# One tile of a projection at a time between score products, with parts of the splitting moved to GpSimd and ScalarE, in a gated attention block with experts

## The chip, the cores and the metric

The kernel runs on one core of a Trainium2 chip. The metric is the device time of one execution in microseconds (us); the time before is the median of three executions. The core's engines are TensorE (PE in the rows; PEld is its weight load), VectorE (DVE), ScalarE (ACT), GpSimd (POOL) and SyncE (SP), which issues most transfers. Each engine takes its instructions in the order in which they stand; waits on semaphores join the engines.

## The reference

Four batches of 512 tokens with 256 channels. Cross attention over a context, added to x with a gate, then a block with rotated self attention, a shared net and routed experts, added with a second gate. The part that matters here:

```python
q = (query @ wq.T + bq).reshape(B, L, H, Dh).transpose(0, 2, 1, 3)   # cross; k and v alike, from ctx
scores = jnp.einsum('bhld,bhsd->bhls', q, k) / scale
attn = jax.nn.softmax(scores, axis=-1)
...
q = (src @ Wq).reshape(Bb, Tt, H, DH).transpose(0, 2, 1, 3)          # self
k = (src @ Wk_c @ Wk).reshape(Bb, Tt, H, DH).transpose(0, 2, 1, 3)
v = (src @ Wv_c @ Wv).reshape(Bb, Tt, H, DH).transpose(0, 2, 1, 3)
q = _apply_rope(q, sin, cos)
k = _apply_rope(k, sin, cos)
attn = jnp.einsum('bhqd,bhkd->bhqk', q, k) / np.sqrt(DH).astype(np.float32)
attn = jax.nn.softmax(attn, axis=-1)
sa = jnp.einsum('bhqk,bhkd->bhqd', attn, v)
sa = sa.transpose(0, 2, 1, 3).reshape(Bb, Tt, C) @ Wo
x = _rmsnorm(src + sa, norm1_w)
```

There are 16 heads of 16 channels. Each query row's softmax needs the row's maximum.

## The kernel before

There are eight attention instances: cross attention of batches 0 to 3, then self attention of batches 0 to 3 (`INST`). Instance n is worked off in 64 steps, 16 for each of four groups of four heads. A step s of a group:

- TensorE makes one transposed score product (L1496, one bank of 512 columns), and at odd steps a pair of maximum products (L1448) that belongs to the pair `LEAD` = 12 pairs, that is 24 steps, further on. After every fourth step it makes the value product (L1476). At step 8 it turns the heads of the group before (L1464), at step 9 the maxima of the next group (L1456).
- ScalarE makes the exponential of each score tile (L807), at step 4 it copies the value result (L714), at step 9 it copies the turned maxima (L719), which two small transfers bring to their rows at step 11.
- VectorE takes the row maximum of each pair (L1023) and at step 8 divides the heads (L1041, L1042). After the eighth maximum of a group it splits the maxima in two parts (L1028, L1029).

Queries and keys are split into three bf16 parts, written to scratch in HBM by SyncE and loaded again as stacks of 96 rows, so that one bf16 product does the work of six. An instance's stack is wanted 24 steps ahead of its first step, because the maxima run ahead.

Each instance also needs a projection. Its tiles (`OWNER` lists them and who empties each: A for ScalarE, V for VectorE) are, for cross attention, two turned tiles of x, two of the context, two query, two key and two value tiles; for self attention two turned tiles, two query tiles (even and odd channels of the rotation), the compressed keys and values, two key and two value tiles. The products are in float32 and pass the array four times. They lie in the same three banks (`SCORE_BANKS`) as the score tiles and the turned maxima. All of these are numbered in one list (`SLOTS`); tile k lies in bank k modulo 3, and `take` lets TensorE start it only when tile k-3 has been emptied. The maximum products and the turned heads have a ring of their own, of two pairs of banks.

`HOOKS` says at which instance, group and step each engine does its share of the next projection: statistics of the rows at step 11 of group 0 (VectorE L927, then small operations on GpSimd), the normalisation at steps 3 and 5 of group 1 (ScalarE L734), and all ten or nine tiles in a row behind step 7 of group 1. The first two projections stand ahead of the loop. For a self instance VectorE multiplies each tile with cosine and sine (L979, L980, L982, L984), adds the halves (L987), makes the first bf16 part (L989), and for the keys the rest (L948); ScalarE makes the second parts (L749) and GpSimd the third (L593). Behind a self instance its output product ("fa": two turned tiles, two product tiles added to the rows at L1004, then row statistics) stands behind step 13 of group 0 of the next.

After the loop follow the shared net, the router and the experts, which are not touched.

## Time and profile before

| | us |
|---|---|
| median of three executions | 829.46 |
| lowest, highest | 829.08, 833.57 |
| the profiled execution itself | 827.23 |
| its span in the trace | 825.4 |
| TensorE busy | 753.1 (91%) |
| VectorE busy | 538.3 (65%) |
| ScalarE busy | 415.4 (50%) |
| GpSimd busy | 194.1 (24%) |

Busy times are shares of the whole span, which has a start, the loop and an end with other limits, so a stage has to be read by itself. Matmuls are pipelined and the durations of single ones overlap: what one costs is read from the starts of neighbours. The bracket at the end of a row is the engine's idle time just ahead and who ended it.

### The profile page before, as it was taken

The numbers are of one execution on the slowest core, as the hardware profiler recorded it, in microseconds if no ns is written. First come the engines' busy times: TensorE is split into PE (matmuls) and PEld (weight loads), VectorE is DVE, ScalarE is ACT, GpSimd is POOL, SyncE is SP. The second block draws the span as 40 slices with busy tenths as digits, with TensorE's granted clock in tenths as the row PEclk, the third lists the DMA queues.
The fourth block names the chain that finished last, engine by engine and source line by source line (L and its number), as shares of the span: only waits on it lengthen the run. The fifth ranks groups of instructions, "written<-read, shape, count | busy, mean of one in ns | idle before, by whom it ended". The sixth has DMA issues, their size and how long they took to land.

```text
span 825.4 us, 10579 instructions
## 1 busy us (share of the span) xinstructions
PE 753.1 (91%) x3606; PEld 344.9 (42%) x3606; DVE 538.3 (65%) x801; ACT 415.4 (50%) x760; POOL 194.1 (24%) x338
## 2 busy tenths in 40 slices
PE   3979999999998899799799879998999999979993
PEld 2522334234333223234323423423744756448883
DVE  3487884884887887888788688771447222442663
ACT  2626777777775676586477457676111122212000
POOL 2440112312312312302210230100102774000553
PEclk9968999999999999899999999999999999999997
DMA  6491241541630540531252053105100447000010
GB/s 198 142 266 41 73 121 56 164 128 49 168 104 33 160 103 1 157 77 37 76 143 52 1 164 74 33 2 167 38 0 34 164 154 253 15 0 2 33 39 33
DMA packets 51573, 73.33 MB, mean 89 GB/s; under 512 B 7232, under 2 KB 42560, under 8 KB 51520
## 3 DMA queue, kind: packets, MB, share of 16 engines
q1 hardware_dynamic: 47936, 63.93, 26.9%
q0 software_dynamic: 3072, 8.46, 2.8%
q8 instruction: 30, 0.49, 0.2%
q10 hardware_dynamic: 512, 0.26, 0.1%
q14 instruction: 23, 0.19, 0.1%
HBM read 45.04 MB, written 27.33 MB: 88 GB/s over the span
## 4 chain that ended last, share of the span: by engine, by line
PE 65%; DVE 14%; ACT 5%; DMA 5%; POOL 4%; issue 4%; SPq 1%; ACTq 0%; DVEq 0%; POOLq 0%
PE ps L1358 29%; PE ps L1476 11%; PE ps L1496 11%; PE ps L1448 10%; DVE negm L1023 5%; PE ps L1353 2%; POOL scrf L668 2%; DVE qk L948 2%; DMA w<-scrk 2%; ACT hS L807 2%; ACT rows L734 1%; DVE bst L927 1%; PE ps L1464 1%; DMA scrk<-mix 1%; PE ps L1456 1%
## 5 line engine op out<-in xcount | busy, mean ns | idle before, releaser
L1023 DVE TENSOR_REDUCE negm<-ps 128x2 f32<-128x1024 f32 x256 | 301.7, 1221 | 46.5 <-PE ps L1448 41.8
L807 ACT ACTIVATE hS<-ps 128x512 f32<-128x512 f32 x512 | 274.5, 599 | 102.5 <-PE ps L1496 100.9
L1448 PE MATMUL ps<-w 96*128 96x512 bf16 x512 | 160.1, 396 | 17.5 <-DVE hS L1042 11.3
L1496 PE MATMUL ps<-w 98*128 98x512 bf16 x512 | 163.4, 390 | 5.5 <-ACT hS L807 3.0
L1476 PE MATMUL ps<-hS,mix 128*17 128x512 f32 x1024 | 138.2, 612 | 0.2
L1496 PEld LDWEIGHTS ps<-w 98*128 98x128 bf16 x512 | 40.4, 98 | 161.2 <-ACT hS L807 83.6
L1448 PEld LDWEIGHTS ps<-w 96*128 96x128 bf16 x512 | 48.5, 100 | 77.0 <-DVE negm L1023 16.2
L1214 DVE SCALAR_TENSOR_TENSOR ctxs<-qk,ps 128x512 f32<-128x512 f32 x32 | 22.0, 687 | 71.7 <-ACT qk L841 71.2
L1358 PE MATMUL ps<-w,hS 128*128 x256 | 57.3, 387 | 4.5 <-issue 4.5
L841 ACT ACTIVATE qk<-ps 128x512 f32<-128x512 f32 x32 | 19.1, 597 | 82.5 <-PE ps L1358 78.6
L1358 PEld LDWEIGHTS ps<-w,hS 128*128 128x128 f32 x256 | 49.8, 195 | 12.3 <-issue 5.3
L571 POOL TENSOR_TENSOR mdif<-bst 128x4 f32<-128x4 f32 x12 | 2.5, 205 | 202.0 <-DVEq L892 202.0
L603 POOL TENSOR_SCALAR hS<-hS,tg 128x256 f32<-128x256 f32 x16 | 14.8, 926 | 149.4 <-DVEq L1046 148.7
L948 DVE TENSOR_TENSOR qk<-qk,mix 128x1024 f32<-128x1024 f32 x9 | 17.8, 1977 | 36.7 <-ACT mix L745 36.0
L1476 PEld LDWEIGHTS ps<-hS,mix 128*17 128x17 f32 x1024 | 17.1, 95 | 55.3 <-ACT hS L807 26.8
L593 POOL TENSOR_TENSOR mix<-qk,mix 128x1024 bf16<-128x1024 f32 x14 | 30.2, 2156 | 29.4 <-ACT mix L749 29.2
L589 POOL TENSOR_TENSOR qk<-qk,mix 128x1024 f32<-128x1024 f32 x7 | 14.9, 2128 | 83.1 <-DVEq L990 49.1
L1358 PE MATMUL ps<-cT,fin 128*128 128x512 f32 x64 | 28.6, 595 | 0.7 <-ACT cT L834 0.7
L1217 DVE SCALAR_TENSOR_TENSOR hS<-ctxs,ps 128x512 f32<-128x512 f32 x32 | 22.0, 687 | 10.4 <-PE ps L1358 10.1
L1358 PE MATMUL ps<-rope_sb,fin 128*128 128x512 f32 x64 | 28.2, 593 | 0.0
L1358 PE MATMUL ps<-wT,fin 128*128 128x512 f32 x64 | 28.1, 592 | 0.0
L1358 PE MATMUL ps<-fout,hS 128*128 128x256 f32 x128 | 28.1, 379 | 0.0
(208 smaller groups left out, 872.9 us busy)
## 6 DMA issues: line engine op xcount, KB each, us to landing
w<-scrq SPq DMA_DIRECT2D x32, 384.0 KB, 3.9
scrq<-mix SPq DMA_DIRECT2D x16, 384.0 KB, 3.3
scrk<-mix SPq DMA_DIRECT2D x24, 256.0 KB, 2.2
scrq<-mix SPq DMA_DIRECT2D x24, 256.0 KB, 2.7
w<-scrk SPq DMA_DIRECT2D x32, 192.0 KB, 4.3
w<-scrk SPq DMA_DIRECT2D x32, 128.0 KB, 4.3
w<-in_L_ffn_W_experts_dram SPq DMA_DIRECT2D x8, 512.0 KB, 7.9
mix<-scrf SPq DMA_DIRECT2D x4, 528.0 KB, 6.3
```

Of the source, the lines that this page charges most:

```text
L593: link(pool.tensor_tensor(parts[X][:, 2], qk[X][:], parts[X][:, 1], ALU.subtract))
L668: pool.indirect_dma_start(dst[:], bass.IndirectOffsetOnAxis(ap=place[:, tile:tile + 1], axis=0), source, None).then_inc(done, 16)
L807: nc.scalar.activation(prob[:, kt % PROB_SLOTS, s % HG, :], slot_bank(("unit", u)), ACT.Exp, scale=SC).then_inc(s_exp, 1)
L841: nc.scalar.activation(th[k % 4], end_full(f"{name}{b}", 2 * p), ACT.Tanh, scale=0.5).then_inc(s_th, 1)
L948: link(V.tensor_tensor(qk[X][:], qk[X][:], parts[X][:, 0], ALU.subtract))
L1023: V.tensor_reduce(negm[:, gi % 2, 2 * t2:2 * t2 + 2, h], ps[:, bank:bank + 2, :], AX.X, ALU.max, negate=True).then_inc(s_re, 1)
L1214: V.scalar_tensor_tensor(out=uu[:, k % 2, :], in0=th[k % 4], scalar=1.0, in1=end_full(f"{name}{b}", 2 * p), op0=ALU.add, op1=ALU.mult).the ...
L1217: V.scalar_tensor_tensor(out=hS[:, b * TT:(b + 1) * TT, p, :], in0=uu[:, k % 2, :].rearrange("p (t j) -> p t j", t=TT), scalar=0.5, in1=en ...
L1358: last = MM(o, w, r, start=(j == 0), stop=(j == len(terms) - 1))
L1448: last = MM(ps[:, bank + t, :], qs[0:STK, g, h, tt * P:(tt + 1) * P], ks[0:STK, g, h, :], start=True, stop=True)
L1476: last = MM(ps[32 * h:32 * h + VM, 6, :], vp[n % 2][:, kt, g * HG + h, :], prob[:, kk % PROB_SLOTS, h, :], start=(kt == 0), stop=(kt == TT ...
L1496: MM(take(("unit", u)), ks[:, g, h, kt * P:(kt + 1) * P], qs[:, g, h, :], start=True, stop=True).then_inc(s_sT, 1)
```

## The change

Nothing that is computed changes. What moves:

- The hooks are now counted in steps from the boundary between instances (negative ones lie in the instance before), and each tile, each emptying and each step of the splitting has a place of its own. The statistics move to step -26, the normalisation to -18 and -16. A cross projection's ten tiles stand behind steps -10, -9, -8, -7, -5, -3, -1, 1, 4 and 6; a self projection's nine behind -10, -9, -6, -4, -2, 0, 1, 4 and 6, the compressed tile now ahead of the queries. The output product's four stand behind 18, 19, 22 and 24. Each is emptied one or two steps later, behind that step's exponential or row maximum.
- The rotation's sum goes from VectorE to GpSimd, the first part of a self instance from VectorE to ScalarE, the rest of the keys from VectorE to GpSimd.
- SyncE issues the loads of context 2 and of x 2 and 3 ahead of stack 1, and that of context 3 behind it.

```diff
+    def hook(n, step, *what):
+        a = n * UNITS + step
+        HOOKS.setdefault((a // UNITS, a // STEPS % NG, a % STEPS), []).append(what)
...
+    SELF_STEPS = [("tile", 0, -10), ("tile", 1, -9), ("tile", 4, -6), ("tile", 2, -4), ("tile", 3, -2), ("tile", 5, 0),
...
+                  ("empty", 0, -9), ("empty", 1, -8), ("empty", 4, -5), ("empty", 2, -3), ("empty", 3, -1), ("empty", 5, 1),
+                  ("empty", 6, 3), ("empty", 7, 5), ("empty", 8, 7),
...
-        for stage_, m_ in HOOKS.get((n_, g_, s_), []):
-            if stage_ in ("proj", "fa"):
-                take_stage(stage_, m_)
+        for what_, m_, i_ in HOOKS.get((n_, g_, s_), []):
+            if what_ in ("tile", "fatile"):
+                SLOTS.append(("proj" if what_ == "tile" else "fa", m_, i_))
...
             stack(0)
-            stack(1)
             next_ctx(2)
             load_x(2)
             load_x(3)
+            stack(1)
+            next_ctx(3)
             for n in range(2, NI):
                 stack(n)
                 if n - 2 < N_LATE:
                     d_, s_ = late[n - 2]
                     sp.dma_start(d_, s_).then_inc(s_wl, 16)
-                if INST[n] == ("c", 2):
-                    next_ctx(3)
 
...
+            def rotated_sum(m, X):
+                pool.wait_ge(s_rot[X], SELF_NO[m])
+                link(pool.tensor_tensor(qk[X][:], qk[X][:], rb[X], ALU.add))
+                pool.sem_inc(s_sum[X], 1)
+
+            def rest(m, X):
+                pool.wait_ge(s_p0[X], m + 1)
+                link(pool.tensor_tensor(qk[X][:], qk[X][:], parts[X][:, 0], ALU.subtract))
+                pool.sem_inc(s_r0[X], 1)
+
+            def third_part(m, X):
+                pool.wait_ge(s_p1[X], m + 1)
+                link(pool.tensor_tensor(parts[X][:, 2], qk[X][:], parts[X][:, 1], ALU.subtract))
+                pool.sem_inc(s_spl[X], 1)
...
-            def first_part(m, X, key):
-                act.wait_ge(s_ta, EMPTIED[key][1])
+            def first_part(m, X):
+                if INST[m][0] == "c":
+                    act.wait_ge(s_ta, EMPTIED["proj", m, 5 + 2 * X][1])
+                else:
+                    act.wait_ge(s_sum[X], SELF_NO[m])
                 ge(act, s_scr[X], m * SCR[X])
                 nc.scalar.activation(parts[X][:, 0], qk[X][:], ACT.Copy).then_inc(s_p0[X], 1)
...
-            def rotate(m, X):
...
-                link(V.tensor_tensor(qk[X][:], qk[X][:], rb[X], ALU.add))
-                ge(dve, s_scr[X], m * SCR[X])
-                link(V.tensor_copy(parts[X][:, 0], qk[X][:]))
-                dve.sem_inc(s_p0[X], 1)
...
+            def rotate(m, X, half):
+                t = 2 + 3 * X + half
+                if half == 0:
+                    ge(dve, s_spl[X], m)
+                    e = full(("proj", m, t))
+                    mark(V.tensor_tensor(qk[X][:, 0, :], e, rope_sb[:, 0, :], ALU.mult))
+                    V.tensor_tensor(qk[X][:, 1, :], e, rope_sb[:, 1, :], ALU.mult).then_inc(s_tv, 1)
+                else:
+                    o = full(("proj", m, t))
+                    mark(V.scalar_tensor_tensor(out=rb[X][:, 0, :], in0=o, scalar=-1.0, in1=rope_sb[:, 1, :],
+                                                op0=ALU.mult, op1=ALU.mult))
+                    V.tensor_tensor(rb[X][:, 1, :], o, rope_sb[:, 0, :], ALU.mult).then_inc(s_tv, 1)
+                    dve.wait_ge(s_tv, EMPTIED["proj", m, t][1])
+                    ready(s_rot[X])
...
+                            if what == "tile":
+                                (cross_tile if INST[m][0] == "c" else self_tile)(m, i)
+                            elif what == "fatile":
+                                self_output(m, i)
...
+                            elif what == "empty" and OWNER[INST[m][0]][i] == "A":
+                                (cross_tile if INST[m][0] == "c" else self_tile)(m, i)
+                            elif what == "part0":
+                                first_part(m, i)
+                            elif what == "part1":
+                                second_part(m, i)
```

The order of the instructions at three places. In the rows `w` names the stacks, `ps` the PSUM banks, `hS` and `mix` the exponentials and values, `rows` the normalised x.

TensorE, projection of the first self instance, before (L1496 is a score product, L1409 and L1413 are the key and value tiles):

```order
L1476 MATMUL ps<-hS,mix 17x512 x4
L1353 MATMUL ps<-identf,rows 128x128 x8
L1358 MATMUL ps<-nT,fq 128x512 x4
L1358 MATMUL ps<-nT,fkvc 128x512 x2
L1409 MATMUL ps<-cT,fkv 128x512 x2
L1413 MATMUL ps<-fkv,cT 128x256 x4
L1496 MATMUL ps<-w 128x512
```

and now, from the score product of step -4 to tile 5 (L1545 is the score product, L1497 the maximum products, L1525 the value product, L1407 with `fq` the queries):

```order
L1545 MATMUL ps<-w 128x512
L1407 MATMUL ps<-nT,fq 128x512 x2
L1545 MATMUL ps<-w 128x512
L1497 MATMUL ps<-w 128x512 x2
L1545 MATMUL ps<-w 128x512
L1407 MATMUL ps<-nT,fq 128x512 x2
L1545 MATMUL ps<-w 128x512
L1497 MATMUL ps<-w 128x512 x2
L1525 MATMUL ps<-hS,mix 17x512 x4
L1545 MATMUL ps<-w 128x512
L1458 MATMUL ps<-cT,fkv 128x512
```

The tiles that stood in one row now have score, maximum and value products between them.

VectorE in the same projection, before, from the key rotation on:

```order
L979 TENSOR_TENSOR qk<-ps,rope_sb 128x512
L980 TENSOR_TENSOR qk<-ps,rope_sb 128x512
L982 SCALAR_TENSOR_TENSOR hT<-ps,rope_sb 128x512
L984 TENSOR_TENSOR hT<-ps,rope_sb 128x512
L987 TENSOR_TENSOR qk<-qk,hT 128x1024
L989 CAST mix<-qk 128x1024
L948 TENSOR_TENSOR qk<-qk,mix 128x1024
L1041 RECIPROCAL rec<-ps 128x16
L1042 TENSOR_TENSOR hS<-ps,rec 128x4x64
```

and now, from the row maxima ahead of the first half rotation to the key's first half:

```order
L1070 TENSOR_REDUCE negm<-ps 128x2 x3
L1025 TENSOR_TENSOR qk<-ps,rope_sb 128x512
L1026 TENSOR_TENSOR qk<-ps,rope_sb 128x512
L1070 TENSOR_REDUCE negm<-ps 128x2
L1029 SCALAR_TENSOR_TENSOR hT<-ps,rope_sb 128x512
L1031 TENSOR_TENSOR hT<-ps,rope_sb 128x512
L1070 TENSOR_REDUCE negm<-ps 128x2
L1025 TENSOR_TENSOR qk<-ps,rope_sb 128x512
L1026 TENSOR_TENSOR qk<-ps,rope_sb 128x512
```

Each pair of rotation products has moved behind a row maximum (L1070), and the sum, the cast and the rest are gone from this engine.

TensorE, projection of cross instance 2, before (`cT,wT` keys, `wT,cT` values):

```order
L1353 MATMUL ps<-identf,rows 128x128 x8
L1353 MATMUL ps<-identf,ctxs 128x128 x8
L1358 MATMUL ps<-nT,wT 128x512 x4
L1358 MATMUL ps<-cT,wT 128x512 x4
L1358 MATMUL ps<-wT,cT 128x256 x8
L1496 MATMUL ps<-w 128x512
```

and now, from the second key tile to the second value tile:

```order
L1407 MATMUL ps<-cT,wT 128x512 x2
L1545 MATMUL ps<-w 128x512 x2
L1497 MATMUL ps<-w 128x512 x2
L1525 MATMUL ps<-hS,mix 17x512 x4
L1545 MATMUL ps<-w 128x512
L1407 MATMUL ps<-wT,cT 128x256 x4
L1545 MATMUL ps<-w 128x512
L1497 MATMUL ps<-w 128x512 x2
L1545 MATMUL ps<-w 128x512
L1407 MATMUL ps<-wT,cT 128x256 x4
```

The two value tiles have moved apart, with one pair of maximum products between them.

## Rows read from the trace of the kernel before

**Rows 1.** Stretches: from:to, length, busy (instructions) per engine, clock, DMA.
```profile
core 0: us, PE busy (x) PEld busy (x) DVE busy (x) ACT busy (x) POOL busy (x), PEclk, DMA share, GB/s
126.33:188.88 62.55, 61.72 (x337) 22.33 (x336) 45.80 (x58) 48.33 (x89) 15.86 (x22) 1.00 0.40 114
...
251.04:317.63 66.59, 60.45 (x321) 19.46 (x320) 54.86 (x66) 44.32 (x84) 15.78 (x21) 0.97 0.33 92
317.63:387.00 69.37, 62.50 (x328) 22.80 (x327) 54.87 (x66) 43.71 (x82) 10.40 (x15) 0.95 0.29 81
387.00:459.00 72.00, 64.88 (x345) 23.66 (x344) 59.32 (x75) 45.45 (x85) 12.09 (x24) 0.98 0.28 78
```

**Rows 2.** Timeline, no projection near: start, length, engine, line, operation [idle before].
```profile
211.59 0.60 PE L1448 MATMUL ps<-w 96*128 96x512 bf16 x2
...
212.11 1.05 PE L1476 MATMUL ps<-hS,mix 128*17 128x512 f32 x8
...
213.10 0.60 PE L1496 MATMUL ps<-w 98*128 98x512 bf16 x2
...
213.53 2.06 ACT L807 ACTIVATE hS<-ps 128x512 f32<-128x512 f32 x4 [0.76 <-PE ps L1496]
...
213.54 0.60 PE L1448 MATMUL ps<-w 96*128 96x512 bf16 x2
...
214.18 2.36 DVE L1023 TENSOR_REDUCE negm<-ps 128x2 f32<-128x1024 f32 x2 [0.46 <-PE ps L1448]
```

**Rows 3.** Timeline, heads and maxima turned, row statistics.
```profile
243.51 0.60 PE L1464 MATMUL ps<-identf,oT 128*128 128x128 f32 x4
...
244.69 0.39 PE L1456 MATMUL ps<-identb,m 128*8 128x128 bf16 x4
...
244.75 0.42 DVE L1042 TENSOR_TENSOR hS<-ps,rec 128x256 f32<-128x256 f32 x1
...
245.11 0.59 ACT L719 ACTIVATE mTs<-ps 8x512 bf16<-8x512 bf16 x1 [0.15 <-PE ps L1456]
...
247.59 1.40 DVE L927 BATCH_NORM_STATS2 bst<-xin 128x6 f32<-128x256 f32 x4
...
249.14 4.62 DVE L1023 TENSOR_REDUCE negm<-ps 128x2 f32<-128x1024 f32 x4
```

**Rows 4.** Timeline, TensorE in a self projection.
```profile
258.13 3.67 PE L1358 MATMUL ps<-nT,fq 128*128 128x512 f32 x8 [0.88 <-ACT nT L766]
...
264.30 0.66 PE L1409 MATMUL ps<-cT,fkv 64*128 64x512 f32 x1 [0.78 <-ACT cT L768]
...
266.84 1.13 PE L1413 MATMUL ps<-fkv,cT 64*128 64x256 f32 x4 [0.59 <-DVE qk L980]
...
268.04 0.39 PE L1496 MATMUL ps<-w 98*128 98x512 bf16 x1
...
274.10 1.03 PE L1448 MATMUL ps<-w 96*128 96x512 bf16 x2 [2.89 <-DVE hS L1042]
```

**Rows 5.** Timeline, VectorE in a self projection.
```profile
332.09 0.69 DVE L979 TENSOR_TENSOR qk<-ps,rope_sb 128x512 f32<-128x512 f32 x1 [0.31 <-PE ps L1413]
...
332.69 0.68 DVE L980 TENSOR_TENSOR qk<-ps,rope_sb 128x512 f32<-128x512 f32 x1
```

**Rows 6.** Timeline, a cross projection.
```profile
131.47 1.06 PE L1353 MATMUL ps<-identf,rows 128*128 128x128 f32 x8 [0.23 <-ACT rows L734]
...
137.08 0.69 ACT L759 ACTIVATE qk<-ps,bqk 128x512 f32<-128x512 f32 x1 [0.97 <-PE ps L1358]
...
143.77 1.42 DVE L966 TENSOR_TENSOR mix<-ps,bv_bc 128x256 f32<-128x256 f32 x4 [0.22 <-DVE qk L948]
```

**Rows 7.** Timeline, an output product of self attention.
```profile
383.68 3.69 PE L1358 MATMUL ps<-fo,nT 128*128 128x256 f32 x16 [0.83 <-ACT nT L788]
...
387.40 0.69 DVE L1004 TENSOR_TENSOR rows<-rows,ps 128x512 f32<-128x512 f32 x1 [1.04 <-PE ps L1358]
...
390.96 0.60 PE L1448 MATMUL ps<-w 96*128 96x512 bf16 x2 [0.34 <-DVE negm L1023]
```

More of the change, by code:

```diff
@@ new lines, in flamingo_block @@
+    CROSS_STEPS = [("tile", 0, -10), ("tile", 1, -9), ("tile", 2, -8), ("tile", 3, -7), ("tile", 4, -5), ("tile", 5, -3),
+                   ("tile", 6, -1), ("tile", 7, 1), ("tile", 8, 4), ("tile", 9, 6),
+                   ("empty", 0, -9), ("empty", 1, -8), ("empty", 2, -7), ("empty", 3, -6), ("empty", 4, -4), ("empty", 5, -2),
+                   ("part0", 0, -1), ("empty", 6, 0), ("empty", 7, 2), ("part0", 1, 3), ("part1", 0, 6), ("part1", 1, 10),
+                   ("empty", 8, 5), ("empty", 9, 7),
+                   ("rest", 0, 0), ("rest", 1, 4), ("part2", 0, 6), ("part2", 1, 10)]
@@ new lines, in flamingo_block @@
+    FA_STEPS = [("fatile", 0, 18), ("fatile", 1, 19), ("fatile", 2, 22), ("fatile", 3, 24),
+                ("faempty", 0, 19), ("faempty", 1, 20), ("faempty", 2, 24), ("faempty", 3, 26), ("fastats", 0, 26), ("nf", 0, 36)]
+    SELF_NO = {m: sum(k_ == "s" for k_, _ in INST[:m + 1]) for m in range(NI)}
+    for n in range(1, NI):
+        m = n + 1
+        if m < NI:
+            hook(n, -26, "stats", m, 0)
+            hook(n, -18, "norm", m, 0)
+            hook(n, -16, "norm", m, 1)
+            for what, i, step in (CROSS_STEPS if INST[m][0] == "c" else SELF_STEPS):
+                hook(n, step, what, m, i)
+        if INST[n - 1][0] == "s":
+            for what, i, step in FA_STEPS:
+                hook(n, step, what, INST[n - 1][1], i)
@@ L334, in flamingo_block @@
         s_spl = [sem(f"parts_ready{i}") for i in range(2)]
+        s_rot = [sem(f"rotation_ready{i}") for i in range(2)]
+        s_sum = [sem(f"rotated_sum{i}") for i in range(2)]
         s_bst = {n: sem(f"{n}_row_statistics") for n in NORMS}
@@ L657, in _ @@
                             add_heads(group_inst(gi - 1)[1], (gi - 1) % NG)
-                        for stage, m in HOOKS.get((n, g, s), []):
-                            if stage == "stats":
+                        for what, m, i in HOOKS.get((n, g, s), []):
+                            if what == "stats":
                                 stats(m)
-                            elif stage == "proj":
-                                split(m)
-                            elif stage == "fa":
+                            elif what == "sum":
+                                rotated_sum(m, i)
+                            elif what == "rest":
+                                rest(m, i)
+                            elif what == "part2":
+                                third_part(m, i)
+                            elif what == "fastats":
                                 row_scale(m, "y")
@@ L1004, in add_tile, with self_output, output_stats @@
                 return V.tensor_tensor(yy, yy, tile.rearrange("p (t n) -> p t n", t=2), ALU.add)
-            def self_output(b):
-                for h in range(TT // 2):
-                    add_tile(src[b], h, full(("fa", b, CT + h))).then_inc(s_tv, 1)
+            def self_output(b, t):
+                add_tile(src[b], t - CT, full(("fa", b, t))).then_inc(s_tv, 1)
+            def output_stats(b):
                 dve.wait_ge(s_tv, EMPTIED["fa", b, 3][1])
@@ L1068, in _ @@
                             heads_out(gi - 1)
[L1069 to L1070 removed]
+                        for what, m, i in HOOKS.get((n, g, s), []):
+                            if what == "stats":
                                 stats(m)
[L1072 to L1076 removed]
+                            elif what == "empty" and OWNER[INST[m][0]][i] == "V":
+                                empty(m, i)
+                            elif what == "faempty" and OWNER["fa"][i] == "V":
+                                self_output(m, i)
+                            elif what == "fastats":
+                                output_stats(m)
+                            elif what == "nf":
                                 norm_y(m)
```

131 lines of the change are left out of this document (49 added, 82 removed).

## Prediction

> **What bounds the kernel now.** I read the stretches first [rows 1]: TensorE is busy for 61.72 of 62.55 us where a cross projection lies, and for 60.45 of 66.59 us and 64.88 of 72.00 us where a self projection lies. So TensorE sets the time; the idle part is 0.83 us in a cross stretch and 6.1 to 7.1 us in a self stretch. Then the timeline between projections [rows 2] gives the metre of the loop. I call a score product S (0.22 us: two of them from 213.10 to 213.54), a pair of maximum products M (0.44), a value product V (0.08 after M's end, 211.59 to 212.11, then 0.99). Four steps are S, S M, S, S M V: 2.82 us. VectorE's row maximum R starts 0.63 after its M starts (213.54 to 214.18), repeats at 1.13 and ends after 1.22 [rows 2, 3]. ScalarE's exponential E starts 0.43 after S, repeats at 0.49 and lasts 0.60 (213.10, 213.53, four in 2.06). Two R in 2.82 us leave VectorE about 0.5 us: it is nearly full. Turning the heads (H, at 243.51) costs 0.44, which is what is left of the way to 244.69 without S, M and 0.08; the turned maxima (X, at 244.69) cost about 0.3 and reach ScalarE after 0.42; VectorE has done with the heads 1.66 after H starts (243.51 to 245.17) [rows 3].
>
> Last, the self burst itself [rows 4]: waits of 0.88, 0.78 and 0.59 us on the emptying of tiles and 2.89 us on VectorE, which first finishes the sum, the first part and the rest. After that wait the granted clock is at its lower level (1.2 GHz) for a while: the shares of 0.97, 0.95 and 0.98 (the next 72 us read 0.98 again) mean 2 x (0.03 x 66.59 + 0.05 x 69.37 + 0.02 x 72 + 0.02 x 72) = 16.7 us at half rate, at most 8.3 us of loss [rows 1].
>
> **What goes.** In the self stages VectorE loses sum, cast and rest. The 2.89 wait and the whole burst end; if nothing took their place, all 6.1 us per self stage would go.
>
> **What comes: the ring of three banks.** Tile k may start only when slot k-3 is empty, and TensorE takes its work in order. In the burst the emptying engine had nothing else queued. Now each emptying stands behind that step's R (or E), and R cannot start before TensorE has issued that step's M. So the wait at a slot is: time from S or M to the end of the emptying, less TensorE's own work from there. I add 0.07 us for the way back from VectorE and 0.15 from ScalarE (estimates, of the size of the ways out). Steps are counted from the boundary, as in the table of steps.
>
> Self stage. A half rotation is 0.60 + 0.68 = 1.28 us [rows 5], so slots emptied by VectorE come free 0.63 + 1.13 + 1.28 + 0.07 = 3.11 us after M starts. TensorE has meanwhile:
> - tile 3 (behind M and S, 0.66): waits 2.45
> - tile 5 (behind M, 0.08, V, S, 1.73): waits 1.38
> - S of step 2 (behind M and tile 6; a four-pass tile takes (264.30 - 0.78 - 258.13) / 3 = 1.80 [rows 4], this one has two passes, 0.90; 1.34): waits 1.77
> - S of step 4 (behind M, 0.08, V, 1.51): waits 1.60
> - by ScalarE: tile 8 for tile 7: 0.80 (E of step 5 starts 1.55 after S of step 4, then 0.49 + 0.61 + 0.15 = 2.80, less 2.00 of work); the turned maxima for tile 1: 0.43 + 0.49 + 0.61 + 0.15 = 1.68 less 1.40 = 0.28
>
> That is 8.28 us against 6.14 idle now. And the products of tiles 5 and 6 (rows 0 to 63 of the array) and 7 (rows 64 to 127) now start at 264.30 together; with tile 8 they take 3.74 - 0.59 = 3.15 us [rows 4]. Alone they take 4 x 0.90 = 3.60: 0.45 more. Per self stage 8.28 - 6.14 + 0.45 = +2.6 us, times 4: **+10.4**.
>
> Cross stage. A turned tile is about 0.5 us, a copy with bias 0.69, two values in 0.75 (four in 1.42) [rows 6]. S of step -7 waits for tile 1: 1.68 - 1.16 = 0.52. Tile 3 waits for tile 2, whose copy stands behind the turned maxima: 0.74 + 0.42 + 0.50 + 0.61 + 0.15 = 2.42, less 1.06: 1.36. Tiles 5 and 7: 0.43 + 0.49 + 0.69 + 0.15 = 1.76 less 0.88, 0.88 each. Tile 9: 0.63 + 1.13 + 0.75 + 0.07 = 2.58 less 0.66: 1.92. S of step 9: 0.63 + 1.22 + 0.4 (estimate, the two small operations behind the eighth R) + 0.75 + 0.07 = 3.1 less 2.17: 0.93. Sum 6.5, against 0.83 now: +5.66, times 2: **+11.3**. Here the burst was almost free: it costs what its products cost.
>
> Output product of self attention, three times in the loop. S of step 22 waits for turned tile 1: 1.68 - 0.88 = 0.80. The second product tile stands behind the heads: H starts 1.73 after M, then 1.66 + 0.05 + 0.69 [rows 7] + 0.07 = 4.20 less 2.17: 2.03. S of step 26: 0.63 + 1.13 + 0.69 + 0.07 = 2.52 less 0.84: 1.68. Sum 4.5, against 0.83 + 0.34 now [rows 7]: +3.34, times 3: **+10.0**.
>
> Statistics of the rows (1.55 from 247.59 to 249.14 [rows 3]) move from step 11 to step 6 of a group, just ahead of the eighth R and the heads. M of step 9 needs that R: 0.63 + 1.13 + 1.55 + 1.22 + 0.07 = 4.60 less 3.27 of work: 1.33. The same sum for step 11 gives 0.3 now. +1.03, times 6: **+6.2**.
>
> **What costs nothing while its cover holds.** POOL's sums, rests and third parts and ScalarE's first parts end by step 16, the first M of the instance comes at step 40, 24 steps or 17 us later; the scratch writes and stack loads lie in that gap. If the cover were gone, the price would be the last of these in full; I take 0 and put 3 us in the range. On the queue of SyncE two x loads and the context loads pass ahead of stack 1, whose parts wait; nothing behind them is wanted before step 40. The short row copies of the maxima may meet these transfers: 0 to 3 us.
>
> **Clock.** Less than nothing is possible: no spell at half rate, -8.3. The other end: as much as the worst stretch now (0.05 x 2 x 69.37 = 6.9 us) in each of 9 stages, 62 us, 31 us of loss, 22.7 more than now. Waits of 1.4 to 2.5 us are nearer to the 2.89 that has a low spell behind it now than to the 0.23 of the cross burst that has none, but each is shorter. I take the same loss as now, 0.
>
> **Sum.** 10.4 + 11.3 + 10.0 + 6.2 = +37.9 on the profiled execution's own 827.2 (span 825.4): 865.1. The median of the runs is 2.2 above it: **867**.
>
> **Rivals.**
> - *The intended one*: the emptyings end under TensorE's products. Then the idle of four self stages (24.6), three output products (3.5), two cross stages (1.7) and the low clock (8.3) go, 0.45 x 4 come: 829.5 - 36.3 = **793**. For it: ScalarE and VectorE are busy for 44 and 55 of 66.6 us [rows 1], so there is room on average. Against it: the slot is wanted by a fixed product, and 3.11 us stand against 0.66. Chance 0.06.
> - *Half of it*: VectorE, without sums and rests, runs nearer to its M, and waits bunch so that one covers the next. Of the walked waits (4 x 8.3 + 2 x 6.5 + 3 x 4.5 + 6 x 1.3 = 68) half goes: 867 - 34 = **833**, and three quarters would give 850. Chance 0.12 in all.
> - *Slower: the clock falls in every stage.* The place is the same rings, the price half of each low spell, and it decides as soon as the gaps are dense enough that the low level follows each stage: 9 spells of the length of the shorter ones now, about 3 us (0.02 x 2 x 72 [rows 1]), are 27 us, 13.5 of loss, 5 more than now: 872; with the worst ones 890. Chance 0.22. On this the Trainium skill, "TensorE: Matmul & The Clock Gate", section "A second HAM failure mode: psum-queue depth-cycling", says that micro-idles of TensorE between groups of products, from cycling through PSUM banks, are enough to make the clock swing. The trace of before shows only a swing behind one long wait; by the page the time would lie at this rival's figures, by the row at 867.
> - *The forecast*, 867: chance 0.60.
>
> **How the numbers follow.** The range takes the forecast with its unknowns: 842 is reached if a little over a third of the 68 us of walked waits falls away, 888 with nearly all of the worst clock. It leaves out the intended case and the lower end of the half case. Faster by over 0.5% (about what a measurement of this kernel can tell from no change): 0.06 and a part of the half case, 0.08. Within 0.5%: 0.04. Slower: 0.88.
>
> **What would show it.** In the changed kernel's trace: TensorE idle ahead of the second rotated product (2.45, by VectorE's L1026), of the first key product (1.4), of the scores of steps 2 and 4 (1.8, 1.6), ahead of the second value tile of a cross stage (1.9, by L1010), and ahead of the second output tile (2.0). A cross stretch of about 68 us instead of 62.5 is the clearest single sign. The step is wrong if these waits are under 1 us; it would then be that the emptying does not stand behind R. No wait on a stack load should appear in the loop. If the clock shares fall under 0.95 in most stretches, the clock rival holds.

## The result, and the profile after

The changed kernel takes 899.36 us (median of ten executions, 894.96 to 903.51); the kernel before, run beside it, 828.76 (825.92 to 833.57). The ratio is 1.084, with an interval of 1.081 to 1.088. The sign was forecast, the size was not: 70.6 us were lost where 38 were expected, and the time lies above the range's upper end of 888.

The profiled execution took 896.04 us, 68.8 more than that of before. By the starts of the score products, the loop grew from 503.4 to 568.4 us (+65.0). What lies after it is unchanged (259.4 and 259.5), and the first score product stands at 66.21 instead of 62.60 (+3.6).

From the page of the changed kernel: busy times, and the granted clock in 40 slices.

```profile
span 894.1 us, 10579 instructions
...
PE 779.7 (87%) x3606; PEld 352.9 (39%) x3606; DVE 512.8 (57%) x779; ACT 422.9 (47%) x768; POOL 225.8 (25%) x352
...
PEclk8968999999998998899898989999999999999997
```

VectorE gave up 26 us and GpSimd took 32, as the change says, yet TensorE, with the same products, is busy for 27 us more and idle besides. In the clock's row the slices of 8 between the first four and the last lie in the loop.

The stretches of the changed kernel, each from step -10 to step 18 around a boundary (28 steps). The first two hold a cross projection, the other four a self projection; the columns are those of [rows 1].

```profile
109.58:150.68 41.10, 35.45 (x177) 14.48 (x176) 20.49 (x26) 25.41 (x45) 11.83 (x8) 1.00 0.28 88
179.32:222.01 42.69, 37.07 (x178) 15.10 (x176) 20.50 (x26) 25.41 (x45) 11.82 (x8) 0.96 0.33 97
250.64:294.71 44.07, 36.36 (x162) 12.70 (x160) 23.81 (x30) 22.71 (x41) 13.45 (x9) 0.92 0.22 69
324.33:369.87 45.54, 37.97 (x161) 13.19 (x160) 23.81 (x30) 22.71 (x41) 13.45 (x9) 0.89 0.19 55
399.07:444.87 45.80, 38.09 (x162) 13.25 (x160) 23.80 (x30) 22.72 (x41) 10.12 (x5) 0.89 0.14 44
487.92:533.65 45.73, 38.03 (x162) 13.25 (x160) 23.81 (x30) 22.71 (x41) 10.11 (x5) 0.89 0.15 43
```

TensorE is idle for 5.6 us in each cross stretch, where the whole cross stretch of [rows 1] had 0.83, and for 7.6 to 7.7 in each self stretch. The clock's share is 0.89 to 0.92 in the self stretches, against 0.95 to 0.98 in the longer ones of [rows 1]. At half rate are 3.4 us in the second cross stage, then 6.8, 10.2, 10.2 and 10.2 in the self ones (added up from the trace's clock records, as all times at half rate below). The prediction called a cross stretch of about 68 us instead of 62.5 the clearest single sign, and the statistics add 1 to it by its own terms: the 64 steps from 109.58 to 179.32 take 69.7 us.

TensorE in the first self projection, which answers to [rows 4]:

```profile
262.42 0.59 PE L1497 MATMUL ps<-w 96*128 96x512 bf16 x2
262.85 0.38 PE L1545 MATMUL ps<-w 98*128 98x512 bf16 x1
265.52 1.98 PE L1407 MATMUL ps<-nT,fq 128*128 128x512 f32 x4 [2.29 <-DVE qk L1026]
...
269.07 0.39 PE L1545 MATMUL ps<-w 98*128 98x512 bf16 x1
270.67 1.12 PE L1458 MATMUL ps<-cT,fkv 64*128 64x512 f32 x2 [1.21 <-DVE hT L1031]
...
275.06 0.60 PE L1545 MATMUL ps<-w 98*128 98x512 bf16 x2 [1.46 <-DVE qk L1026]
...
278.62 0.39 PE L1545 MATMUL ps<-w 98*128 98x512 bf16 x1 [1.53 <-DVE hT L1031]
...
281.56 1.22 PE L1462 MATMUL ps<-fkv,cT 64*128 64x256 f32 x2 [0.52 <-ACT mix L818]
```

VectorE in the same place:

```profile
263.05 1.23 DVE L1070 TENSOR_REDUCE negm<-ps 128x2 f32<-128x1024 f32 x1 [2.91 <-PE ps L1497]
264.19 0.68 DVE L1025 TENSOR_TENSOR qk<-ps,rope_sb 128x512 f32<-128x512 f32 x1
264.79 0.68 DVE L1026 TENSOR_TENSOR qk<-ps,rope_sb 128x512 f32<-128x512 f32 x1
```

This is the mechanism of the forecast, row by row. The maximum products start at 262.42, the row maximum at 263.05 (+0.63), the half rotation at 264.19 (+1.14), and the next tile at 265.52, 3.10 after the maximum products (forecast: 3.11). VectorE had been idle for 2.91 us before that row maximum, the last 0.7 of them with the tile that it was to empty already full (its last product, at 261.77, lasts 0.59), but the row maximum stood ahead of it. The 2.89 us wait of [rows 4] is gone. In its place stand four waits on VectorE's half rotations, of 1.21 to 2.29 us, and two short ones on ScalarE's emptyings, 0.20 and 0.52.

The second value tile of the first cross stage and the score product of its step 9, which answer to [rows 6]:

```profile
138.58 1.99 PE L1407 MATMUL ps<-wT,cT 128*128 128x256 f32 x8 [1.76 <-DVE mix L1010]
...
143.87 0.39 PE L1545 MATMUL ps<-w 98*128 98x512 bf16 x1 [0.89 <-DVE mix L1010]
```

The second product tile of an output product, and the score product of its step 26, which answer to [rows 7]:

```profile
456.90 1.99 PE L1407 MATMUL ps<-fo,nT 128*128 128x256 f32 x8 [1.58 <-DVE rows L1050]
...
461.46 0.60 PE L1545 MATMUL ps<-w 98*128 98x512 bf16 x2 [1.59 <-DVE rows L1050]
```

One place was not in the forecast. VectorE ahead of the sixth boundary, where the statistics (L971) of one instance follow the scaling of rows (L978) of another by two steps:

```profile
469.58 1.66 DVE L978 SCALAR_TENSOR_TENSOR rows<-rows,scale,n_bc 128x256 f32<-128x256 f32 x4
471.39 1.23 DVE L1070 TENSOR_REDUCE negm<-ps 128x2 f32<-128x1024 f32 x1
472.54 1.39 DVE L971 BATCH_NORM_STATS2 bst<-xin 128x6 f32<-128x256 f32 x4
474.07 1.23 DVE L1070 TENSOR_REDUCE negm<-ps 128x2 f32<-128x1024 f32 x1
```

and TensorE behind it:

```profile
475.45 1.01 PE L1497 MATMUL ps<-w 96*128 96x512 bf16 x2 [1.84 <-DVE negm L1070]
...
478.73 1.91 PE L1525 MATMUL ps<-hS,mix 128*17 128x512 f32 x8
```

The value products take 1.91 us instead of 1.05 [rows 2]: from 475.5 to 482.3 TensorE ran at 1.2 GHz. Steps 38 to 54 take 17.99 us here, 5.8 more than the 12.15 without additions.

### The profile page after: what moved, and what is told of

Same layout as the page of the kernel before. It is cut to its first block, busy times and chain, and to the rows that moved or that the text cites. A ratio compares the mean times of both kernels' runs of the same rounds, so it can differ in the third digit from the quotient of the medians.

```text
span 894.1 us, 10579 instructions
## 1 busy us (share of the span) xinstructions
PE 779.7 (87%) x3606; PEld 352.9 (39%) x3606; DVE 512.8 (57%) x779; ACT 422.9 (47%) x768; POOL 225.8 (25%) x352
## 4 chain that ended last, share of the span: by engine, by line
PE 64%; DVE 13%; ACT 10%; issue 6%; DMA 3%; POOL 2%; SPq 1%; ACTq 1%; DVEq 0%; POOLq 0%
PE ps L1407 29%; PE ps L1545 11%; PE ps L1525 9%; PE ps L1497 9%; ACT hS L851 5%; DVE negm L1070 5%; PE ps L1402 2%; POOL scrf L711 2%; PE ps L1462 1%; DMA w<-mTs 1%; ACT rows L777 1%; PE ps L1505 1%; DVE bst L971 1%; PE ps L1513 1%; DMA hT<-in_L_ffn_Wk_dram 1%
## 5 line engine op out<-in xcount | busy, mean ns | idle before, releaser
L1070 DVE TENSOR_REDUCE negm<-ps 128x2 f32<-128x1024 f32 x256 | 306.4, 1223 | 176.8 <-PE ps L1497 171.5
L851 ACT ACTIVATE hS<-ps 128x512 f32<-128x512 f32 x512 | 280.8, 598 | 198.6 <-PE ps L1545 197.5
L1545 PE MATMUL ps<-w 98*128 98x512 bf16 x512 | 171.8, 393 | 30.6 <-DVE hT L1031 6.1
L1497 PE MATMUL ps<-w 96*128 96x512 bf16 x512 | 161.2, 398 | 12.6 <-DVE negm L1070 12.4
L1525 PE MATMUL ps<-hS,mix 128*17 128x512 f32 x1024 | 139.1, 616 | 0.2
L1545 PEld LDWEIGHTS ps<-w 98*128 98x128 bf16 x512 | 42.8, 98 | 194.8 <-ACT hS L851 71.6
L1497 PEld LDWEIGHTS ps<-w 96*128 96x128 bf16 x512 | 50.1, 100 | 71.7 <-issue 22.4
L1407 PE MATMUL ps<-w,hS 128*128 x256 | 57.1, 386 | 4.4 <-issue 4.4
L1407 PEld LDWEIGHTS ps<-w,hS 128*128 128x128 f32 x256 | 49.6, 194 | 12.2 <-issue 5.3
L622 POOL TENSOR_TENSOR qk<-qk,hT 128x1024 f32<-128x1024 f32 x8 | 18.8, 2346 | 111.9 <-DVEq L936 111.9
L1525 PEld LDWEIGHTS ps<-hS,mix 128*17 128x17 f32 x1024 | 17.1, 96 | 56.7 <-issue 31.6
L627 POOL TENSOR_TENSOR qk<-qk,mix 128x1024 f32<-128x1024 f32 x12 | 25.5, 2127 | 53.2 <-ACT mix L791 53.2
L762 ACT ACTIVATE mTs<-ps 8x512 bf16<-8x512 bf16 x32 | 18.8, 587 | 26.2 <-PE ps L1505 25.9
L1407 PE MATMUL ps<-nT,fq 128*128 128x512 f32 x32 | 20.8, 784 | 10.0 <-DVE qk L1026 9.2
L1407 PE MATMUL ps<-cT,fin 128*128 128x512 f32 x64 | 28.6, 595 | 0.7 <-ACT cT L878 0.7
L1407 PE MATMUL ps<-rope_sb,fin 128*128 128x512 f32 x64 | 28.2, 593 | 0.0
L1407 PE MATMUL ps<-wT,fin 128*128 128x512 f32 x64 | 28.1, 592 | 0.0
L1407 PE MATMUL ps<-fout,hS 128*128 128x256 f32 x128 | 28.1, 379 | 0.0
```

The lines of the kernel that those rows point to most:

```text
L622: link(pool.tensor_tensor(qk[X][:], qk[X][:], rb[X], ALU.add))
L627: link(pool.tensor_tensor(qk[X][:], qk[X][:], parts[X][:, 0], ALU.subtract))
L762: nc.scalar.activation(mTs[:, gi % 2, :], slot_bank(("turned", gi))[:, 0:L // 2].bitcast(BF16)[0:MPART * HG, :], ACT.Copy).then_inc(s_mts, 1)
L851: nc.scalar.activation(prob[:, kt % PROB_SLOTS, s % HG, :], slot_bank(("unit", u)), ACT.Exp, scale=SC).then_inc(s_exp, 1)
L1070: V.tensor_reduce(negm[:, gi % 2, 2 * t2:2 * t2 + 2, h], ps[:, bank:bank + 2, :], AX.X, ALU.max, negate=True).then_inc(s_re, 1)
L1407: last = MM(o, w, r, start=(j == 0), stop=(j == len(terms) - 1))
```

## The experiments

**The order within a step.** If the waits come from emptyings that stand behind the row maximum and the exponential, it must be enough to put them ahead, with every tile where the change has it.

```diff
                         q = (gi * STEPS + s) // 2 + LEAD
+                        for what, m, i in HOOKS.get((n, g, s), []):
+                            if what == "empty" and OWNER[INST[m][0]][i] == "V":
+                                empty(m, i)
+                            elif what == "faempty" and OWNER["fa"][i] == "V":
+                                self_output(m, i)
                         if s % 2 and q < N_PAIRS:
                             row_max(q)
...
                         kt = gi * TT + s // HG
+                        for what, m, i in HOOKS.get((n, g, s), []):
+                            if what == "empty" and OWNER[INST[m][0]][i] == "A":
+                                (cross_tile if INST[m][0] == "c" else self_tile)(m, i)
+                            elif what == "faempty" and OWNER["fa"][i] == "A":
+                                turned_attention(m, i)
                         act.wait_ge(s_sT, u + 1)
```

> The changed kernel, but in each step ScalarE and VectorE empty a tile ahead of that step's exponential or row maximum, not behind it; tiles, steps and engines are as in the change. Theory A (the emptying stands behind a row maximum that waits for TensorE's own next products, and the bank ring makes TensorE wait for it): in a self stage the waits of 2.3, 1.2, 1.5 and 1.5 us on VectorE's half rotations fall to 0.8 us or less each, the 1.9 us ahead of the second value tile of a cross stage to 0.3 us, those on ScalarE vanish; some 40 us of waits and at least 10 us of low clock go: 840 to 855 us. Rival B (tiles between score products are dear by themselves, by broken-up weight loads and the clock, wherever the emptying stands): 885 us or more.

Measured: 832.63 us (829.43 to 834.71), 1.002 of before, interval 1.000 to 1.005. That is 67 us less than the changed kernel, and below the 840 to 855 that I expected. VectorE at the same place of this kernel, where L1071 is the row maximum:

```profile
245.05 0.69 DVE L1026 TENSOR_TENSOR qk<-ps,rope_sb 128x512 f32<-128x512 f32 x1 [1.90 <-PE ps L1409]
245.66 0.68 DVE L1027 TENSOR_TENSOR qk<-ps,rope_sb 128x512 f32<-128x512 f32 x1
246.25 1.22 DVE L1071 TENSOR_REDUCE negm<-ps 128x2 f32<-128x1024 f32 x1
```

and TensorE's next tile there:

```profile
246.39 1.98 PE L1409 MATMUL ps<-nT,fq 128*128 128x512 f32 x4 [0.62 <-DVE qk L1027]
```

VectorE now waits for the tile, and TensorE for 0.62 us instead of 2.29. The loop is 503.95 us, its idle of TensorE 26.8 instead of 69.15, its time at half rate 9.8 instead of 54.3. The self stretches of 28 steps take 33.97 us, ten to twelve less. So the order decides, and the low clock goes when the waits go.

**VectorE's share of it.** The same, but ScalarE's emptyings stay behind its exponentials.

```diff
                         kt = gi * TT + s // HG
-                        for what, m, i in HOOKS.get((n, g, s), []):
-                            if what == "empty" and OWNER[INST[m][0]][i] == "A":
-                                (cross_tile if INST[m][0] == "c" else self_tile)(m, i)
...
                         act.wait_ge(s_sT, u + 1)
```

> As e1, but only VectorE empties its tiles ahead of the row maximum; ScalarE's emptyings stay behind the exponential as in the change. Theory A by its terms: VectorE's waits (in a self stage 2.3 + 1.2 + 1.5 + 1.5, in a cross stage 1.9 + 0.9) carry the most, ScalarE's (0.5 + 1.3 + 2 x 0.7 in a cross stage, 0.9 in a self stage) stay: 2 x 3.2 + 4 x 0.9 = 10 us over e1's 832.6, and some low clock: 840 to 850. If the gain of e1 came from ScalarE: 870 or more.

Measured: 846.01 us (843.91 to 848.77), 1.019 of before (1.013 to 1.024), as expected. A cross stretch and a self stretch of this kernel:

```profile
173.64:211.97 38.33, 35.27 (x177) 14.47 (x176) 20.45 (x26) 25.38 (x45) 11.82 (x8) 1.00 0.36 108
240.61:275.79 35.18, 33.33 (x161) 11.80 (x160) 24.17 (x30) 22.69 (x41) 13.43 (x9) 1.00 0.28 86
```

Of the 67 us VectorE's order is worth 53 and ScalarE's 13. ScalarE's part lies in both kinds of stretch: nearly 3 us in each of two cross stretches (38.33 against 35.40 with both), where the forecast had four of its six waits on ScalarE, and 1.2 in each of four self stretches (35.18 against 33.98).

**The clock by itself.** The waits stay as they are, and TensorE makes products in them whose results nobody reads (float32, 128x256, in the maxima's own banks, with other work's weights).

```diff
+            def fill(count):
+                pe.wait_ge(s_w, 16 * N_LARGE)
+                ge(pe, s_re, ring.n - 1)
+                for j in range(count):
+                    MM(ps[:, 2 + 2 * (ring.n % 2), 0:D], fo[:, 0, 0:P], fo[:, 0, :], start=True, stop=True)
+
+            FILL = {("c", 9): 4, ("s", 3): 5, ("s", 5): 3, ("s", 8): 1, ("fa", 3): 4}
+            FILL_STEP = {2: 3, 4: 3}
```

> The changed kernel with products that nobody reads put into TensorE's longest waits: 128x256 float32 products of the output weights, about 0.43 us each, written to the bank pair that the next maximum products overwrite; 5 ahead of the second rotated query tile, 3 ahead of the first key tile, 3 ahead of the scores of steps 2 and 4, 1 ahead of the last value tile, 4 ahead of the second value tile of a cross stage and of the second output tile. They should fit into the waits of 2.3, 1.2, 1.5, 1.5, 0.5, 1.9 and 1.9 us. If the low clock of the changed kernel (some 54 us of the loop at half rate in its trace, 24 in that of before) comes from these gaps and costs half of its length: the spells shrink to 25 us or less and the time falls by 10 to 18 us, to 881 to 889. If the low clock costs nothing because TensorE waits anyhow: 899 or, by fills that run over, more.

Measured: 874.65 us (873.31 to 877.13), 1.053 of before (1.047 to 1.059): 24.7 less than the changed kernel, with more work and the same waits; I had expected 10 to 18 less. The second cross and the first self stretch of it, which answer to the second and third of the changed kernel's stretches:

```profile
175.55:216.66 41.11, 37.18 (x186) 15.99 (x184) 20.49 (x26) 25.39 (x45) 11.81 (x8) 1.00 0.34 101
245.28:286.49 41.21, 40.25 (x191) 17.25 (x190) 24.07 (x30) 22.70 (x41) 13.42 (x9) 1.00 0.24 74
```

The clock is at its full share, and the self stretches take 41.2 instead of 44.1 to 45.8. In the loop the time at half rate falls from 54.3 to 8.9 us and the loop by 20.9: 0.46 us for each. The start of this execution was 3.3 us shorter as well. By that rate the changed kernel's loop loses 25 us to the clock, and that of the kernel before, with 23.6 us at half rate, 11. Of the 25, 21 are shown by taking them away; the 11 are an estimate, since nothing was put into the waits of the kernel before. The 44 us that this version still lies above the kernel before stand in waits, whose ends the added products do not move, and in tiles that stand apart. On this the Trainium skill, "TensorE: Matmul & The Clock Gate", section "A second HAM failure mode: psum-queue depth-cycling", holds that small idles between groups of products, as they come from cycling through PSUM banks, are enough to make the clock swing. This pair of runs agrees with it: waits of 0.5 to 2.3 us with nothing in them, 54.3 us at half rate; with products in them, 8.9.

**Statistics at another place.** They stand 53 steps ahead of the boundary instead of 26, which is step 11 of group 0 again, as in the kernel before.

```diff
-            hook(n, -26, "stats", m, 0)
+            hook(n, -53, "stats", m, 0)
```

> The changed kernel with the row statistics at step 11 of group 0 again, as before the change. If they cost what the traces show (1.3 us of wait in each of six instances, in one of them with the scaling of rows 2.3 us and a spell of low clock): 885 to 891 us. If the wait only shifts to the next full queue of VectorE: within 2 us of 899.

Measured: 887.69 us (887.01 to 890.86), 1.070 of before (1.066 to 1.074): 11.7 less than the changed kernel, as expected. It is no clean price, however. A self stretch of it, against the third of the changed kernel's stretches:

```profile
242.76:289.89 47.13, 40.81 (x162) 13.70 (x160) 24.85 (x34) 22.82 (x41) 13.33 (x14) 0.82 0.21 64
```

TensorE is idle for 6.3 us here instead of 7.7, and yet the stretch is 3 us longer, since the clock's share fell from 0.92 to 0.82. Over the loop the idle time fell by 10.8 us while the time at half rate rose by 9.9, to 64.2. Fewer waits don't mean a better clock in every case.

**The projections in a row again.** Engine moves and statistics as in the change; only the tiles stand in one row behind step 9 (and step 13 for the output products), and are emptied there.

```diff
+    CROSS_STEPS = [("tile", t_, 9) for t_ in range(10)] + [("empty", t_, 9) for t_ in range(6)] + [("part0", 0, 9)] + [
...
+    SELF_STEPS = [(w_, t_, 9) for w_ in ("tile", "empty") for t_ in range(9)] + [
+        ("sum", 0, 9), ("sum", 1, 9), ("part0", 0, 12), ("part0", 1, 15), ("rest", 0, 12), ("rest", 1, 15),
...
+    FA_STEPS = [(w_, t_, 13) for w_ in ("fatile", "faempty") for t_ in range(4)] + [("fastats", 0, 13), ("nf", 0, 28)]
```

> The changed kernel with its engine moves (sum, rests, third parts on GpSimd, first parts on ScalarE), its early statistics and its order of transfers, but all tiles of a projection in a row again, behind step 9 of the instance, and the output product behind step 13. Theory A: the loss by interleaving is gone; what stays of the change is about 9 us by the statistics and up to 3.6 us at the start, and VectorE's 2.9 us wait per self stage is gone as well: 815 to 832 us. Rival C (the moved operations on GpSimd and ScalarE cost the time): 850 us or more.

Measured: 825.21 us (821.67 to 830.13), 0.994 of before (0.991 to 0.997). So the moves between engines, together with the dearer place of the statistics and the rows of tiles behind step 9 instead of step 7 of group 1, are a gain of about 5 us; with the statistics' price of 7 to 12 us (the first by the loop of the experiment on them, the second by its median) the moves would be worth 12 to 17 without it, an estimate from these two runs. What the changed kernel loses, 74 us against this one, comes from breaking up the rows of tiles in this order.

**One kind of projection alone.** As the last one, with the cross projections tile by tile as in the change.

```diff
-    CROSS_STEPS = [("tile", t_, 9) for t_ in range(10)] + [("empty", t_, 9) for t_ in range(6)] + [("part0", 0, 9)] + [
+    CROSS_STEPS = [("tile", 0, -10), ("tile", 1, -9), ("tile", 2, -8), ("tile", 3, -7), ("tile", 4, -5), ("tile", 5, -3),
...
```

> As e2 (all of the change but in bursts), with the two cross projections of the loop tile by tile as in the change, emptied behind the exponential and the maximum. If the terms add up, it is e2's 825.2 plus what two cross stages lost in the changed kernel's trace, 20.0 less 13.6 us each: 836 to 841 us. If interleaved stages disturb each other and one alone is cheap: under 832.

Measured: 837.83 us (835.32 to 840.50), 1.009 of before (1.005 to 1.013): 12.6 more than its pair, as expected. The two cross stages cost what the sum of the prediction said (11.3) and a little more.

**The order of the loads.** The kernel before, with context 2 and x 2 and 3 loaded ahead of stack 1.

```diff
             stack(0)
-            stack(1)
             next_ctx(2)
             load_x(2)
             load_x(3)
+            stack(1)
```

> The kernel before with one edit: the loads of context 2 and x 2 and 3 are issued ahead of stack 1, as in the change. If the 3.6 us that the first score product came later in the changed kernel's trace are due to these transfers: 2 to 4 us over before, first score product near 66 us. If the start varies from execution to execution or was set by something else: within 1 us of before, or late in one profile alone.

Measured: 832.55 us (827.22 to 838.74), 1.001 of before (0.997 to 1.004). The first score product stands at 63.38. The order of the loads is not the cause of the later start. The clock was lower there, but that does not settle it either. The first 62 us of the kernel before:

```profile
0.00:62.00 62.00, 41.03 (x136) 21.57 (x136) 32.90 (x57) 22.34 (x33) 23.86 (x88) 0.89 0.70 202
```

and the changed kernel:

```profile
0.00:62.00 62.00, 40.65 (x134) 22.23 (x134) 30.92 (x55) 22.43 (x33) 23.90 (x88) 0.84 0.71 201
```

The share is 0.05 lower, which is 2 x 0.05 x 62 = 6.2 us more at half rate. But the kernel just measured has 22.8 us at half rate ahead of its first score product, that of the experiment before it 20.8, and they start the loop at 63.38 and 61.94; the changed kernel has 24.2. What made its start late stays open. The nine other kernels that are made from the changed one have their first score product at 61.9 to 63.1, with the same transfers ahead of it, so the 3.6 us most likely belong to that one execution.

**A version that beats both.** Emptyings first, statistics at -53, the output tiles emptied one step earlier, and the scaling of rows away from the statistics.

```diff
+                ("faempty", 0, 19), ("faempty", 1, 20), ("faempty", 2, 23), ("faempty", 3, 25), ("fastats", 0, 26), ("nf", 0, 43)]
...
+            hook(n, -53, "stats", m, 0)
```

> A version for speed: e1, with the statistics at step 11 of group 0 again, the two output tiles emptied one step earlier (steps 23 and 25, ahead of the maximum) and the scaling of the rows at step 43, away from the maxima's split and the heads. By the terms of the traces: 832.6 less 8.5 (six waits of 1.3 and its excess in one instance), less 7 (0.83 + 1.67 in three output products, some left), less 1.5: 812 to 820 us.

Measured: 810.90 us (810.33 to 812.12), 0.976 of before (0.972 to 0.979), just below what was expected. The loop takes 486.1 us; TensorE is idle for 11.8 us in it and 3.5 us are at half rate. A cross and a self stretch of it:

```profile
166.99:202.51 35.52, 35.15 (x177) 14.31 (x176) 21.12 (x30) 25.32 (x46) 12.93 (x14) 1.00 0.39 117
229.99:264.34 34.35, 33.19 (x161) 11.63 (x160) 25.19 (x34) 22.98 (x42) 13.38 (x14) 1.00 0.30 92
```

**Does it need the tiles apart?** First the cross projections in a row again in that version, emptied at step 10.

```diff
+    CROSS_STEPS = [("tile", t_, 9) for t_ in range(10)] + [("empty", t_, 10) for t_ in range(10)] + [("part0", 0, 10), ("part0", 1, 10),
```

> The version for speed with the cross projections in one burst behind step 9 of their instance, self projections still tile by tile. A cross burst waits 0.3 us and costs what its products cost; tile by tile with early emptying it cost the same within 1 us in the traces: within 3 us of the version for speed, either way. If breaking up the burst costs by itself: 3 to 6 us faster than that version.

Measured: 811.23 us (809.83 to 811.88), 0.975 of before (0.971 to 0.979): no difference. The cross stretch takes 34.75 us instead of 35.52, though TensorE is idle for 0.56 us in it instead of 0.37. Ten tiles apart thus cost about 0.8 to 1.0 us more than ten in a row, without any wait. The rows of the changed kernel show where: a tile starts 0.53 after maximum products (271.95 to 272.48), where a score product starts after 0.44 [rows 2], and the value tiles of a self projection, on 64 rows of the array, start 0.32 after a score product (278.62 to 278.94) instead of 0.22.

Then both kinds in a row.

```diff
+    SELF_STEPS = [("tile", t_, 9) for t_ in range(9)] + [("empty", t_, 10) for t_ in range(9)] + [
+        ("sum", 0, 10), ("sum", 1, 10), ("part0", 0, 13), ("part0", 1, 16), ("rest", 0, 13), ("rest", 1, 16),
```

> The version for speed (b1) with cross and self projections in one burst behind step 9, emptied ahead of the exponential and maximum of step 10; sum, first parts, rests and third parts where the change has them. A self stage tile by tile with early emptying costs 12.9 to 13.3 us over the bare loop in b1's trace, the burst of e2 about 16: 4 x 3 = 10 to 13 us slower than b1, 821 to 825. If the interleaving gives nothing once the sums are on GpSimd: within 2 us of b1's 810.9.

Measured: 814.57 us (813.59 to 816.63), 0.982 of before (0.978 to 0.986). Both expectations missed. TensorE's waits in its first self projection and behind it:

```profile
251.26 0.66 PE L1453 MATMUL ps<-cT,fkv 64*128 64x512 f32 x1 [0.78 <-ACT cT L805]
...
253.81 1.13 PE L1457 MATMUL ps<-fkv,cT 64*128 64x256 f32 x4 [0.60 <-DVE qk L1020]
...
265.99 0.88 PE L1540 MATMUL ps<-w 98*128 98x512 bf16 x2 [2.24 <-ACT hS L849]
```

The old waits of [rows 4] are back, and a new one of 2.24 at the exponential, a few steps behind the burst. ScalarE and GpSimd ahead of it (L788 makes the second part, L620 the rest, L599 is one of the small operations of the row statistics):

```profile
264.39 1.06 ACT L788 ACTIVATE mix<-qk 128x1024 bf16<-128x1024 f32 x1 [1.59 <-POOLq L621]
...
260.68 1.04 POOL L599 TENSOR_TENSOR scale<-nvar,mhalf 128x4 f32<-128x4 f32 x1
...
262.18 2.13 POOL L620 TENSOR_TENSOR qk<-qk,mix 128x1024 f32<-128x1024 f32 x1 [0.18 <-POOL shift L601]
```

ScalarE's second part of the queries stands ahead of the exponential and waits 1.59 us for GpSimd's rest, and the rest stands behind the small operations of the statistics, which fill GpSimd from 258.76 to 262.0. In the last self stage, which has no statistics near it, the second part starts without a wait (461.56) and TensorE's wait is missing. So it is again work that waits, standing ahead of work that frees a bank; no run moved it away. Setting the self tiles apart is worth 3.4 us here (814.57 against 811.23), and both kinds 3.7, once the emptyings come first. Part of that is this one wait, in two stages, and most of what the best version has over the kernel before doesn't need the tiles apart.

## Why the prediction was wrong in size

The failed step is the term for the clock: it was put at 0 and measured about 15 us. Beside it the stage terms were some 12 us too small. The loop's 65.0 us, in parts: a stage's excess is its time less that of the same steps without additions (21.47 us for steps -10 to 18, 12.15 for steps 38 to 54), after against before, with half of its time at half rate taken off.

| term | forecast | measured, about |
|---|---|---|
| self stages | 10.4 | 13 |
| cross stages | 11.3 | 13 |
| output products | 10.0 | 12 |
| statistics | 6.2 | 9 |
| scaling of the rows at step 36 | no term | 2 |
| clock | 0 | 15 |
| the loop, 1 us by rounding and small waits included | 37.9 | 65 |
| ahead of the loop, in this execution | 0 | 3.6 |

- **The mechanism held.** The waits that the prediction named are all there: 2.45 forecast and 2.29 read ahead of the second rotated product, 1.38 and 1.21, 1.77 and 1.46, 1.60 and 1.53; 1.92 and 1.76 in the cross stage; 2.03 and 1.58, 1.68 and 1.59 in the output product. Part of each difference is a matter of reading: from 262.85 + 0.22 to 265.52 are 2.45 us, and the bracket says 2.29, since it counts from a modelled end. TensorE's idle time in the loop grew from 30.4 to 69.2 us, by 38.8; the forecast, without the 1.8 for products that no longer overlap, had 36.1. The waits were sized rightly in sum. The experiment with only the order changed shows their cause.
- **The clock was the step that failed.** I took "the same loss as now, 0" for a cost that I had bounded at -8.3 and +22.7, though the walked waits of 1.4 to 2.5 us had just been called nearer to the one with a low spell behind it than to the one without. The row that I named as the nearest said more than 0. The time at half rate rose by 30.7 us in the loop, which is 15 at one half each, or 14 by the 0.46 of the experiment with added products. These are two single traces, but all executions agree in the direction: the mean granted clock is 0.937 to 0.952 in those of the changed kernel, and 0.956 to 0.972 in the 29 of the kernel before that were run beside the first experiments. The rival "the clock falls in every stage" had the mechanism right, and its sign came (shares under 0.95 in four of the six stretches above), but the places are not quite its own: five of its nine stages have low spells and one run of statistics has; the first cross stage and the output products have none. It reckoned with 27 us at half rate, and there are 47.8 without the 6.5 at the loop's start. With the measured 15 us alone the forecast would have stood at 882, with the stages' 12 alone at 879, both inside the range; together they and the late start make 898.
- **The stage terms were short by 12 us together**, none by much. What stands behind it: (a) a tile that stands alone costs 0.08 to 0.10 us without any wait, by the cross stretches with tiles apart and in a row; times 68 tiles (9 x 4, 10 x 2, 4 x 3) an estimate of 5 to 7 us; I had only the 0.45 for overlapping halves of the array. (b) A wait of 0.20 ahead of the first rotated product, which I had not walked. (c) The statistics: I had walked one place and multiplied by six. Five cost 1.5 to 1.9 us instead of 1.33; the sixth, which meets the scaling of rows two steps earlier on the same engine, 2.4, and 3.4 more by the clock; and at the old place they had cost about 0.2 each and not 0.3. (d) The scaling of the rows at step 36, which I had not walked, delays the row maximum behind it: steps 38 to 54 take 1.1 us more in the seventh instance and 1.3 in the eighth, where no statistics lie. (e) In the output products a wait of 0.77 at step 19 that I had not walked, in two of the three. In the other direction, several walked waits of the cross stages came out shorter than forecast.
- **The costs put at zero held, but for 1 us.** No stack load ends a wait in the loop of the changed kernel. The short row copies of the maxima, which had 0 to 3 us in the range, end two, of 0.50 at 306.62 and 0.43 at 381.71; GpSimd's and ScalarE's longer chains of parts don't show. The exchanged loads cost nothing that can be measured.
- **The intended rival** asked for emptyings under TensorE's products. It fails as the change is written, and mostly by the order within a step: turning that round gives 67 of the 106 us that lie between the kernel and this rival's 793. With the statistics, the output tiles' emptying and the scaling of the rows moved too, the kernel comes to 810.9, within 18 us of it.
- **The range** should have reached higher. The clock's upper end of 22.7 and the stage terms' shortfall add; I had counted the first nearly in full and given the second nothing, since I had treated a walk of one stage as exact for all of them.

## What to carry to other kernels

Where two engines share a ring of buffers and take their work in order, write the work that frees a buffer ahead of work that itself waits for something later in the producer's row; the same instructions in the two orders take 899 and 833 us here. When small waits are added to TensorE in dense groups, give the clock a cost of its own, of the size of its loss per wait at the nearest place in the trace, and not zero. And when a term is multiplied by its count, look at each of its places for a neighbour that makes one of them dearer.

## What was not expected of the hardware

- Products that nobody reads, put in the waits, made the kernel 24.7 us faster (899.36 to 874.65): each us less at half rate gave back 0.46 us.
- Less idle time did not always mean less time at half rate: 58.3 us of idle with 64.2 at half rate after the statistics had moved, 69.2 with 54.3 before; and one execution of the kernel before, with only its loads exchanged, had 38.6 us at half rate with 31.4 of idle, where another had 23.6 with 30.4. A part of the clock's behaviour is not settled by these runs.
- A float32 tile between bf16 products cost about 0.1 us at its edges, without a wait that a row shows (a cross stretch of 35.52 us with ten tiles apart, of 34.75 with ten in a row).
